# Holding back the second half of each step's indirect transfers in a graph attention kernel

**Profiler page.** How to read it: one execution, slowest core, us unless ns; L and a number is a source line. 1 busy time by engine, 2 the same in 40 slices (tenths; PEclk the granted TensorE clock), 3 DMA queues, 4 the chain that set the end, 5 groups by cost and what they waited for, 6 DMA issues and landing times. The chain is left out here.

```text
span 2730.1 us, 55353 instructions
## 1 busy us (share of the span) xinstructions
PE 1995.8 (73%) x15474; PEld 1599.9 (59%) x15475; DVE 1770.0 (65%) x4796; ACT 1030.5 (38%) x2145; POOL 1897.0 (69%) x1841
## 2 busy tenths in 40 slices
PE   4887877777777777777338888877888888777315
PEld 3775755556555555555226666666676767666214
DVE  6776655555555555555317878878778788787766
ACT  0001322222222222222025556566565565665204
POOL 4222777777777777777767777777777777777345
PEclk9999988888888888888656787667777886667655
DMA  5212211212111112112024444444444444445403
GB/s 191 64 47 65 77 52 52 60 52 59 53 52 59 53 52 58 54 52 58 7 64 108 109 108 109 110 108 108 109 108 110 109 108 110 108 109 98 65 20 98
DMA packets 143801, 218.08 MB, mean 80 GB/s; under 512 B 40177, under 2 KB 100511, under 8 KB 143485
## 3 DMA queue, kind: packets, MB, share of 16 engines
q0 software_dynamic: 70528, 133.75, 20.0%
q1 hardware_dynamic: 60203, 74.08, 9.2%
q10 hardware_dynamic: 13018, 9.60, 1.4%
HBM read 188.81 MB, written 28.48 MB: 80 GB/s over the span
## 5 line engine op out<-in xcount | busy, mean ns | idle before, releaser
L695 POOL DMA_INDIRECT sorted_records<-rank_record,rank_row x832 | 863.4, 1038 | 283.8 <-issue 253.3
L1032 POOL DMA_INDIRECT attend_kv<-kv_rows,attend_rec x880 | 864.9, 983 | 280.5 <-issue 267.7
L1093 PE MATMUL attend_sum_ps<-attend_wv,attend_hot 128*128 128x136 f32 x1760 | 378.6, 398 | 82.5 <-ACT attend_piece L1199 52.8
L1093 PEld LDWEIGHTS attend_sum_ps<-attend_wv,attend_hot 128*128 128x128 f32 x1760 | 352.9, 295 | 97.3 <-issue 97.1
L1061 PE MATMUL attend_q_ps<-q,attend_hot_t 128*128 x2640 | 349.9, 255 | 78.3 <-DVE attend_prod L1248 69.8
L1061 PEld LDWEIGHTS attend_q_ps<-q,attend_hot_t 128*128 128x128 bf16 x2640 | 256.9, 103 | 167.1 <-issue 99.9
L864 DVE COPY rank_record<-meta 128x24 int32 (+1 forms) x104 | 21.2, 204 | 496.6 <-DMA sorted_records<-rank_record,rank_row 492.2
L1248 DVE TENSOR_TENSOR attend_prod<-attend_q_ps,attend_kv 128x512 f32<-128x512 f32 x220 | 142.1, 687 | 237.0 <-DMA attend_kv<-kv_rows,attend_rec 237.0
L1176 ACT CAST attend_hot<-attend_hot_b 128x1024 f32<-128x1024 bf16 x110 | 222.0, 2018 | 95.1 <-DVE attend_hot_b L1305 81.2
L1239 DVE TENSOR_TENSOR acc<-attend_sum_ps,acc 128x136 f32 x880 | 218.3, 294 | 5.5 <-PE attend_sum_ps L1093 3.0
L806 ACT COPY rank_hot_lo_t<-rank_turn_ps 128x1024 bf16<-128x1024 bf16 x104 | 105.2, 1012 | 278.9 <-PE rank_turn_ps L711 235.8
(11 more groups left out here) (263 smaller groups left out, 4136.7 us busy)
## 6 DMA issues: line engine op xcount, KB each, us to landing
rank_edges<-in_edge_attr SPq DMA_DIRECT2D x103, 512.0 KB
attend_kv<-kv_rows,attend_rec POOLq DMA_INDIRECT x880
sorted_records<-rank_record,rank_row POOLq DMA_INDIRECT x832
sorted_records<-prepare_blank POOLq DMA_DIRECT2D x8, 888.0 KB, 12.0
attend_rec<-sorted_records SPq DMA_DIRECT2D x110, 64.0 KB
merge_rows<-prepare_zero POOLq DMA_DIRECT2D x2, 1800.0 KB, 24.2
kv_rows<-prepare_kv_out ACTq DMA_DIRECT2D x9, 320.0 KB
finish_add<-merge_rows SPq DMA_DIRECT2D x1, 2880.0 KB, 14.8
```

The lines of the kernel that those rows point to most:

```text
L695: pool.indirect_dma_start(rec_dram[:, :], bass.IndirectOffsetOnAxis(ap=row[:, v, t:t + 1], axis=0), record[:, v, t, :], None).then_inc(sca ...
L1032: pool.indirect_dma_start(kv[:, v, t, :], None, kv_dram[:, :], bass.IndirectOffsetOnAxis(ap=rec[:, v, t, H + 2:H + 3], axis=0)).then_inc(k ...
L1093: mm = pe.matmul(sum_ps[:, bank, i * W:(i + 1) * W], hot[:, u, t, :], wv[:, v % 4, t, :], start=True, stop=True)
```

**Timings so far.**

- median of 3 runs: 2730.9 us (2730.5 to 2730.91)
- the profiled execution: 2731.86 us, its span 2730.1 us
- GpSimd (POOL) busy: 1897.0 us (69%)
- TensorE (PE) busy: 1995.8 us (73%)
- VectorE (DVE) busy: 1770.0 us (65%)
- ScalarE (ACT) busy: 1030.5 us (38%)
- queue of the indirect transfers (q0): 133.75 MB, 20.0% of 16 DMA engines' span
- first to last ranking transfer issued: 268.7 to 1384.4 us
- first to last attention transfer issued: 1394.9 to 2529.9 us

**Computes.**

```python
q = (x @ q_w.T + q_b).reshape(n, HEADS, HEAD_DIM)
k = (x @ k_w.T + k_b).reshape(n, HEADS, HEAD_DIM)
v = (x @ v_w.T + v_b).reshape(n, HEADS, HEAD_DIM)
row, col = (edge_index[0], edge_index[1])
scores = jnp.einsum('ehd,ehd->eh', q[row], k[col]) / jnp.sqrt(jnp.float32(HEAD_DIM))
scores = scores + edge_emb @ eb_w.T + eb_b
seg_max = jax.ops.segment_max(scores, row, num_segments=n)
exp_scores = jnp.exp(scores - seg_max[row])
seg_sum = jax.ops.segment_sum(exp_scores, row, num_segments=n)
attn = exp_scores / (seg_sum[row] + 1e-10)
weighted_v = attn[..., None] * v[col]
out = jax.ops.segment_sum(weighted_v, row, num_segments=n)
out = out.reshape(n, HIDDEN)
return out @ out_w.T + out_b
...
x = _layernorm(x + gnn(x, ...), axis=-1)
```

**Patch.** In each ranking step and each attention step GpSimd waits, between the fourth and the fifth indirect transfer, until the semaphore of that buffer set shows that the first four of this step have landed. A semaphore increment that carries the wait goes with it. Nothing else differs; the transfers, their order and their sizes are the same.

```diff
@@ -692,6 +692,9 @@
                 pool.wait_ge(meta_kept, s + 1)
                 pool.sem_inc(c["carrier"], 1)
                 for t in range(G):
+                    if t == G // 2:
+                        pool.wait_ge(scattered[v], 16 * G * k + 16 * t)
+                        pool.sem_inc(c["carrier"], 1)
                     pool.indirect_dma_start(rec_dram[:, :], bass.IndirectOffsetOnAxis(ap=row[:, v, t:t + 1], axis=0),
                                             record[:, v, t, :], None).then_inc(scattered[v], 16)
 
@@ -1029,6 +1032,9 @@
                 pool.wait_ge(rec_in[v], 16 * (k + 1))
                 pool.sem_inc(c["carrier"], 1)
                 for t in range(G):
+                    if t == G // 2:
+                        pool.wait_ge(kv_in[v], 16 * G * k + 16 * t)
+                        pool.sem_inc(c["carrier"], 1)
                     pool.indirect_dma_start(kv[:, v, t, :], None, kv_dram[:, :],
                                             bass.IndirectOffsetOnAxis(ap=rec[:, v, t, H + 2:H + 3], axis=0)
                                             ).then_inc(kv_in[v], 16)
```

**After the run.** New time over old: 1.152, so slower.

The kernel takes 3146.75 us (median; 3143.54 to 3152.68) where it took 2730.9: 1.152 times as long, 95% interval 1.151 to 1.153. The profiled execution has a span of 3144.7 us against 2730.1, 414.6 us more, and its trace accounts for all of them.

A forecast was written before the change was run, and what follows sets the result against it. GpSimd's back-to-back indirect transfers were taken to bound ranking and attention. 214 stops x 2.25 = 482 us, and a few us more at attention's end, gave 2731 + 489 = 3220 us, range 3110 to 3310.

The forecast's parts named there:

- the size of one stop: Each of 214 stops in ranking and attention costs at least 1.66 us, 2.62 with the whole slow wake; 2.25 taken.
- all on the path: GpSimd has no slack in ranking or attention, other engines only wait a little longer, so all 482 us lengthen the kernel.
- The rival named ahead: Fourth landing reported before the fifth issue, or transfers issued faster, so time stays 2731 us; within 0.2% had chance 0.02.
- The lag of the landing: VectorE starts 1.96 us after attention's eighth transfer, 2.26 or 1.3 in ranking; 1.96 less the 0.30 gap gives 1.66 us.
- The slow restart: GpSimd's first ranking transfer starts 0.96 us after the VectorE result that frees it, against 0.30 ordinarily; raises a stop to 2.62.
- a few us more: Extra cost at the end of attention, where landings lag further, added to the 482 us to make 489 us.

**Why the prediction was right.**

The forecast was 3220 us, slower with a chance of 0.97, and the kernel took 3146.75. The change costs 416 us and not 489. The direction and the mechanism hold; the size of one stop was off in both stages, and the two errors have opposite signs, so that the closeness of the sum is in part luck.

**The main cause.** GpSimd issues indirect transfers back to back in both stages, 1.27 us from one to the next, and sets the pace of both. The change makes it stand 214 times until a transfer that it has just issued has landed, and to go on takes it another 0.80 us. The added idle time before its transfers is 174.0 us in ranking and 268.7 in attention; with -32.8 and +11.8 us in the transfers themselves and -7.1 us at the start of the merge stage that is the 414.6 us by which the span grew. With 212 such waits aimed at the transfers of the step before, which had landed already (but for two at the very end), the kernel took 2733.5 us where the unchanged one took 2735.1, so the standing costs, not the waiting instruction. With the stops of ranking alone it took 2863.5 us: the stages add up.

**That it is all on the path: right.** The prediction held that no other engine would hide or add anything. VectorE's busy time is 1768.9 us (1770.0 before) and its wait for gathers grew from 237.0 to 510.3 us, while TensorE's granted clock fell from 0.77 to 0.70, and GpSimd's transfers waited no longer for either. The rival named ahead, that the fourth landing comes before the fifth transfer is due or that the transfers behind a stop go out faster, did not come about: the landings come 1.14 and 1.85 us after the issue against a gap of 0.30, and behind a stop a gather still takes 0.95 us and the next one follows after 0.30.

**The lag of the landing: near in attention, too long in ranking.** The prediction took 1.96 us for both stages, from how long after the eighth gather's issue VectorE starts. In attention the awaited fourth gather lands after 1.85 us. In ranking the fourth scatter lands after 1.14 us, and this is the step that failed. Of the two lags that the prediction had read in ranking, 2.26 and 1.3 us, the shorter is the usual one: in the kernel before, VectorE starts 1.23 to 1.36 us after the eighth scatter's issue in 67 of 98 steps, 0.16 us of which are its own start. In the other 31 it starts after 1.88 to 2.85 us, and in 28 of these, and in none of the 67, the 512 KB load of edge features was issued 0.22 to 1.6 us before the eighth scatter's issue ended. The fourth has that load beside it in 3 of 104 stops. In a kernel where the stop awaited a scatter with the load beside it, the landing took 3.06 us; with the load cut to an eighth, ranking's idle time fell by 155.5 us.

**The slow restart: right in kind, too short as taken.** The prediction had seen GpSimd start 0.96 us after the VectorE result that freed it, and took 0.59 us of that for a stop. The runs show 0.80 us from the landing to the next transfer, in every stop of the changed kernel and of the one with the stop before the seventh transfer. The two terms make 1.14 + 0.80 - 0.30 = 1.64 us in ranking and 1.85 + 0.80 - 0.30 = 2.35 us in attention, by medians; by the mean gaps of 1.98 and 2.78 us they are 1.68 and 2.48, with the slow landings of the last three attention steps (gaps of 5.4 to 6.5 us) in them, which the prediction named as "a few us more".

**Missing from the prediction: VectorE holds GpSimd's transfers.** One indirect transfer takes 0.97 us, but in ranking before the change 115 of 832 took more than 1.1 us, and every one of those overlaps rank_hot_lo or rank_hot_hi, VectorE operations that read two inputs in SBUF. The timeline before, an operation of VectorE first and the transfer of GpSimd that began in it:

```profile
1181.80 1.21 DVE L612 TENSOR_TENSOR rank_hot_lo<-iota_r,lo 128x1024 bf16<-128x1024 bf16 x1
```

```profile
1181.89 1.96 POOL L695 DMA_INDIRECT sorted_records<-rank_record,rank_row  x1 [0.30 <-issue]
1184.15 0.97 POOL L695 DMA_INDIRECT sorted_records<-rank_record,rank_row  x1 [0.30 <-issue]
```

The transfer ends 0.84 us after the operation (1183.85 against 1183.01); over the 99 scatters that began under rank_hot_lo that distance is 0.84 to 0.86 us, whatever their length, and for 102 of 103 gathers that began under attend_wv it is 0.82 to 0.86. None of the 109 gathers that began under attend_prod, which reads one of its inputs from PSUM, took over 0.96 us. The Trainium skill says in "SBUF — State Buffer", section "Who interferes with whom", that a VectorE instruction with two SBUF inputs contends with a GpSimd instruction that reads SBUF, that the lock between the two engines is exclusive, and that the order of issue decides who blocks; the trace agrees, with the 0.84 us above. The stop happens to lie under rank_hot_lo, so that 53 scatters are long after and not 115, and ranking's transfers took 32.8 us less; in attention attend_wv lay over the seventh gather before the change (1.10 us on average there, 0.95 after) and lies over the fifth with it (1.28 us, 1.04 before), which costs 11.8 us more. With the stop two transfers later both moved as this says: ranking's transfers 852.8 us (863.4 unchanged, 830.6 with the stop before the fifth), attention's 847.4 (864.9, 876.7).

So the step that was off is the size of one stop, ranking's above all: 2.25 us taken, 1.36 us measured, 104 x 0.89 = 93 us too much. Attention's was 2.55 against 2.25, 110 x 0.30 = 33 us too little. The first outweighs the second, which is why the time came below the forecast and inside its range. In ranking the lag alone was 0.82 us too long (1.96 against 1.14), the shorter transfers, which the forecast did not have at all, add 0.32, and the restart takes back 0.21.

**What to carry to other kernels.**

Where an engine that issues transfers sets the pace, a wait for its own last transfer costs the lag of the landing plus the restart, less the ordinary gap, each time; the same wait aimed at transfers issued four or more earlier cost nothing here. Read the lag for the transfer that will be awaited, not for another one of the same step: a 512 KB load beside a scatter took its landing from 1.14 to 3.06 us. And moving a stop moves what collides with it, so a constant price for each stop can mislead: it missed the 416 us here by 73, and with the stop before the second transfer it missed by 240.

**What the runs showed of the hardware beyond that.**

- GpSimd starts its next indirect transfer 0.80 us after the landing that it stands for, where VectorE, which waits for the same kind of landing, starts 0.13 us after it (in the kernel before, 1.94 us after the last gather's issue, of which the landing takes 1.81).
- With the stop before the second transfer, GpSimd starts 3.15 us after the landing in every twelfth step, 8 stops in each stage, and 0.80 us after it in all but one of the others. The kernels with the stop before the fifth or the seventh have no such restart. The cause is open.
- A met wait and a semaphore increment between two indirect transfers add nothing that shows: the gap stays at 0.30 us.
- A 512 KB load beside a scatter of 128 rows of 64 bytes puts its landing off from 1.14 to 3.06 us (median); 64 KB, to 1.50 us (median) in 44 of 103 stops.
- Gather packets of 4096 bytes that start 0.25 to 1 us behind a burst of 64 stores of 16 bytes take 780 to 970 ns on average, and 225 ns when they start 3 to 5 us behind it. "DMA: Bandwidth & Descriptors" of the Trainium skill, section "Specifications", has transfers under 512 bytes done as a read and a write back; no run here shows that. That the stores are the cause was read from when the packets start; no run took the stores away.
- The landings of the last three attention steps are late (gaps of 5.4 to 6.5 us after the change). There the packets themselves are slow: 273 of the 274 gather packets that started between the end of the awaited issue and the landing took over 400 ns, on average 680 to 820 ns in each step. What makes them slow no run shows.
